# Toeplitz stage: loads into the lower and the upper 56 partitions on two queues

## The chip, the cores and the metric

The kernel runs on the eight cores of one Trainium2 chip; each core computes one image of the batch, with no exchange between them. A core has TensorE (PE in the profile), VectorE (DVE), ScalarE (ACT), GpSimd (POOL) and SyncE (SP), and 16 DMA engines that move data for all of them. The metric is the device time in microseconds of the slowest core.

## What is computed

The input is 8 x 56 x 56 x 192, and two layers follow each other, each with a group norm ahead of it and a residual around it. The change lies in the first, whose middle is this:

```python
qv = q * v
o1 = _toeplitz(qv.reshape(b * h, w, D1), a1).reshape(b, h, w, D1)
o2 = _toeplitz(jnp.transpose(qv, (0, 2, 1, 3)).reshape(b * w, h, D1), a2)
o2 = jnp.transpose(o2.reshape(b, w, h, D1), (0, 2, 1, 3))
out = p * (o1 + o2)
return out @ o_w.T + o_b
```

For each of the D1 = 576 channels, `_toeplitz` multiplies the 56 x 56 image by a 56 x 56 Toeplitz matrix, once along the rows and once along the columns. The second layer is a selective scan in four directions; nothing in it is touched.

## The kernel before

The kernel is a row of stages, each a block of its own with a barrier of all engines behind it: the first norm and the tables of the Toeplitz matrices, the projections (`mixer_projections`), the Toeplitz stage (`mixer_toeplitz`), the output projection (`mixer_out`), and then the scan's stages.

The projections write `q * v` to two DRAM tensors, `gated_w` and `gated_h`, one as the image and one as its transpose. The Toeplitz stage takes the 576 channels in DC = 6 portions of CP = 96, numbered k. For one channel both sums are one matrix product over 112 rows: the tile `left` holds the Toeplitz matrix in partitions 0 to 55 and the image in 56 to 111, the tile `right` the transposed image in 0 to 55 and the other Toeplitz matrix in 56 to 111. So each k needs four loads of 56 partitions with 56 x 96 numbers in each:

- `right[0:56]` from `gated_h` (lower),
- `left[56:112]` from `gated_w` (upper),
- `right[56:112]` from `tables`, through `windows` (upper),
- `left[0:56]` from `toeplitz` (lower).

There are two pairs of buffers, used in turn: even k have `ta_left` and `ta_right`, which the class `ToeplitzAhead` owns, odd k `tp_left` and `tp_right`. For k = 0 nearly all is loaded during the projections; only the last eight columns are left for the stage itself (`load_columns`, line 409).

SyncE issues the loads of k as soon as the products of k - 2 are done, `after(sp, summed, (k - 1) * NG)` in line 581, so at the stage's start those of k = 0 and 1, and then one k at a time. TensorE computes the products of k in NG = 6 groups of 16 channels (line 605); ahead of the first group it waits for the loads of this k, by the semaphores `image_in` and `matrices_in` (lines 596 and 598). ScalarE copies each group from its bank to the tile `tp_o` (line 638), a copy whose end frees the bank; there are two banks. With k = 1 to 4, TensorE turns what k - 1 gave, by 56 transposes behind the products of k (line 615), and VectorE multiplies it by `p` (line 648). With k = 5 the turning of k = 4 stands between the groups. Each engine's instructions run in the order in which the code writes them.

Of the kernel before, what the change touches and what calls it, by code (L numbers as in the profile page):

```python
# [17 lines left out]
SIDE = 56  # L18
# [11 lines left out]
DC = D1 // CP  # L30
LAGS = 2 * SIDE - 1
TOK = 2 * SIDE
# [55 lines left out]
def after(eng, sem, count):  # L88

    if count > 0:  # L90
        eng.wait_ge(sem, count)
# [297 lines left out]
def windows(table):  # L389

    return bass.AP(tensor=table.tensor, offset=table.offset, ap=[[CP, SIDE], [CP, SIDE], [1, CP]])


class ToeplitzAhead:
# [13 lines left out]
        eng.dma_start(self.left[0:SIDE], toeplitz[0]).then_inc(self.matrices_in, 16)  # L408

    def load_columns(self, eng, gated_w, gated_h, cols, sem):  # L410

        eng.dma_start(self.right[0:SIDE, cols], gated_h[0, :, cols]).then_inc(sem, 16)
        there = slice(SIDE - cols.stop, SIDE - cols.start)
        eng.dma_start(self.left[SIDE + there.start:SIDE + there.stop], gated_w[0, there]).then_inc(sem, 16)

# [141 lines left out]
def mixer_toeplitz(nc, p, ahead, gated_w, gated_h, tables, toeplitz, ident):  # L557


    with ExitStack() as ctx:  # L560
        S = Scope(nc, ctx, "tp")
        left, right = ([first, S.sb(n, [TOK, SIDE, CP])] for first, n in ((ahead.left, "left"), (ahead.right, "right")))

        UPPER = 64
        both = S.sb("o", [UPPER + SIDE, SIDE, CP])
        rows = lambda k: slice(k % 2 * UPPER, k % 2 * UPPER + SIDE)
        GC = 16
        PER = GC // 2
        NG = CP // GC
        op = [S.ps(f"op{i}", [SIDE, 2, 512]) for i in range(2)]  # L570
        NTP = 4
        tp = [S.ps(f"tp{i}", [CP, BLK]) for i in range(NTP)]
        matrices_in, image_in = S.sem2("matrices_in"), S.sem2("image_in")
        summed, o_ready, turned, gate = (S.sem(n) for n in ("summed", "o_ready", "turned", "gate"))
        block = ctx.enter_context(nc.Block())

        @block.sync
        def _(sp):
            for k in range(DC):

                after(sp, summed, (k - 1) * NG)
                s = k % 2
                if k == 0:
                    ahead.load_columns(sp, gated_w, gated_h, slice(ahead.COLUMNS, SIDE), image_in[s])
                else:
                    sp.dma_start(right[s][0:SIDE], gated_h[k]).then_inc(image_in[s], 16)
                    sp.dma_start(left[s][SIDE:TOK], gated_w[k]).then_inc(image_in[s], 16)
                    sp.dma_start(right[s][SIDE:TOK], windows(tables[0, k])).then_inc(matrices_in[s], 16)
                    sp.dma_start(left[s][0:SIDE], toeplitz[k]).then_inc(matrices_in[s], 16)

        @block.tensor
        def _(pe):
            def products(k, g):
                s, at = k % 2, k * NG + g
                if g == 0:
                    pe.wait_ge(image_in[s], (k // 2 + 1) * 32)
                    if k:
                        pe.wait_ge(matrices_in[s], (k + 1) // 2 * 32)
                    else:
                        pe.wait_ge(ahead.matrices_in, ahead.LOADS * 16)  # L600

                after(pe, o_ready, at - 1)
                for r in range(GC):
                    c = g * GC + r
                    ins = pe.matmul(op[at % 2][:, r // PER, r % PER * SIDE:(r % PER + 1) * SIDE], left[s][:, :, c], right[s][:, :, c], start=True, stop=True)  # L605
                ins.then_inc(summed, 1)

            def turn(k, blocks):
                pe.wait_ge(o_ready, (k + 1) * NG)
                for n in blocks:  # L610
                    at = k * NB + n

                    after(pe, gate, at - NTP + 1)
                    for j in range(COLS):
                        ins = pe.transpose(tp[at % NTP][:, j * SIDE:(j + 1) * SIDE], both[rows(k), n * COLS + j], ident[rows(k), rows(k)])  # L615
                    ins.then_inc(turned, 1)

            TURN = {2: range(0, 4), 4: range(4, NB)}  # L620
            for k in range(DC):
                for g in range(NG):
                    if k == DC - 1 and g in TURN:
                        turn(k - 1, TURN[g])
                    products(k, g)
                if 0 < k < DC - 1:
                    turn(k - 1, range(NB))
            turn(DC - 1, range(NB))

        @block.scalar  # L630
        def _(act):
            for k in range(DC):

                after(act, turned, (k - 1) * NB)
                for g in range(NG):
                    at = k * NG + g
                    act.wait_ge(summed, at + 1)
                    act.copy(both[rows(k), :, g * GC:(g + 1) * GC].rearrange("h w (t r) -> h t r w", t=2),  # L638
                             op[at % 2][:, :, 0:PER * SIDE].rearrange("h t (r w) -> h t r w", w=SIDE)).then_inc(o_ready, 1)

        @block.vector
        def _(dve):
            for k in range(DC):
                for n in range(NB):
                    at = k * NB + n
                    dve.wait_ge(turned, at + 1)
                    mine = p[:, k, n * BLK:(n + 1) * BLK]
                    dve.tensor_tensor(mine, tp[at % NTP][:], mine, ALU.mult).then_inc(gate, 1)  # L648
# [1285 lines left out]
```

## Time and profile before

| what | us |
|---|---|
| time, median of 3 runs | 1170.43 (1168.86 to 1171.6) |
| time of the profiled execution | 1163.4 |
| its span, core 4, the slowest | 1161.6 |
| spans of the other cores | 1149.3 to 1160.5 |
| TensorE busy | 942.5 (81%) |
| VectorE busy | 725.1 (62%) |
| GpSimd busy | 616.2 (53%) |
| ScalarE busy | 515.6 (44%) |
| SyncE's DMA queue (q1) | 167.37 MB, 56.4% of 16 engines |
| ScalarE's DMA queue (q10) | 0.29 MB, 0.1% of 16 engines |

The span goes from the first to the last instruction of one core; the time holds what lies around it too. Busy shares are means over stages with different limits, so they say little of the one stage that the change touches, which goes from about 188 to 350 us. A stage is read by its waits, and by the time from one k to the next.

### The profile page before, as it was taken

What the parts mean: (1) busy time and instruction counts of PE and PEld (TensorE: products, weight loads), DVE (VectorE), ACT (ScalarE), POOL (GpSimd) and SP (SyncE); (2) the same over time, 40 slices, a digit from 0 to 9 for tenths busy, and PEclk for the clock granted to TensorE, in tenths of its full rate; (3) what the DMA queues carried; (4) which work ended last, traced back from release to release, by engine and by line L of the source; (5) the groups of instructions that cost most, each with busy time, mean ns of one, the idle gap of its engine ahead of it and who ended that gap; (6) DMA issues with size and microseconds to landing.
All of it is one profiled execution on the core that took longest, in us unless ns stands there. A gap on an engine that the chain in (4) does not pass through costs nothing. (4 is left out here: it accounts for less than half of the span.)

```text
span 1161.6 us, 32487 instructions; the slowest of 8 cores (1149.3 to 1161.6 us)
## 1 busy us (share of the span) xinstructions
PE 942.5 (81%) x13046; PEld 830.5 (71%) x13046; DVE 725.1 (62%) x1345; ACT 515.6 (44%) x1251; POOL 616.2 (53%) x530
## 2 busy tenths in 40 slices
PE   2399996788886968999745999888999999991777
PEld 1377785788886855787645899788899888881554
DVE  2622220011125845879975799787899899994995
ACT  2144443333333315779743444333444444441554
POOL 2400000000004035674508999897999999993893
PEclk9999997788887979999876899897999999996799
DMA  9266787888803001344587355676754444416993
GB/s 191 83 191 188 190 203 167 186 186 182 188 19 89 1 8 64 99 132 142 153 229 172 108 143 140 185 212 165 202 149 134 129 125 136 128 53 166 248 266 94
DMA packets 139942, 169.72 MB, mean 146 GB/s; under 512 B 52465, under 2 KB 123409, under 8 KB 137858
## 3 DMA queue, kind: packets, MB, share of 16 engines
q1 hardware_dynamic: 139650, 167.37, 56.4%
q8 instruction: 104, 1.70, 0.7%
q14 instruction: 44, 0.36, 0.1%
q10 hardware_dynamic: 144, 0.29, 0.1%
HBM read 106.89 MB, written 67.95 MB: 151 GB/s over the span
## 5 line engine op out<-in xcount | busy, mean ns | idle before, releaser
L1523 ACT ACTIVATE sc_e<-sc_ps_diff 128x672 f32<-128x672 f32 x112 | 81.8, 730 | 231.1 <-PE sc_ps_diff L1438 231.1
L1475 PEld LDWEIGHTS sc_ps_yd<-sc_xdt,sc_m 64*56 64x56 f32 x5376 | 162.7, 131 | 15.5 <-issue 9.9
L1475 PE MATMUL sc_ps_yd<-sc_xdt,sc_m 64*56 64x32 f32 x5376 | 160.5, 214 | 9.4 <-issue 9.4
L1389 POOL TENSOR_TENSOR sc_w_high<-sc_u,sc_masks 128x672 fp32r<-128x672 f32 x112 | 147.3, 1315 | 12.9 <-PE sc_ps_diff L1438 10.5
L1389 POOL TENSOR_TENSOR sc_w_low<-sc_u,sc_masks 128x672 fp32r<-128x672 f32 x112 | 147.2, 1315 | 0.0
L108 POOL TENSOR_TENSOR mo_gl<-space,mo_gh 96x1344 fp32r<-96x1344 f32 x1 | 4.4, 4421 | 245.7 <-ACT mo_gh L690 245.7
L648 DVE TENSOR_TENSOR space<-tp_ps_tp,space 96x448 f32<-96x448 f32 x42 | 23.3, 613 | 152.7 <-PE tp_ps_tp L615 152.2
L1577 DVE TENSOR_TENSOR sc_m<-sc_e,sc_ps_misc 128x672 f32<-128x672 f32 x112 | 95.1, 849 | 21.8 <-ACT sc_e L1523 21.7
L638 ACT COPY tp_o<-tp_ps_op 56x896 f32<-56x896 f32 x36 | 59.4, 1650 | 104.6 <-PE tp_ps_op L605 104.6
L1438 PE MATMUL sc_ps_diff<-sc_w_high,sc_later_r 128*128 128x336 f32 x224 | 86.0, 388 | 19.0 <-POOL sc_w_low L1389 18.9
L1399 POOL TENSOR_TENSOR sc_kept<-sc_state,sc_ecum 128x384 f32<-128x384 f32 x112 | 94.5, 844 | 1.8 <-DVE sc_state L1592 1.6
L909 POOL TENSOR_TENSOR si_u<-si_u,si_part 128x448 f32<-128x448 f32 x56 | 66.6, 1189 | 52.2 <-ACT si_part L996 46.9
L1693 POOL TENSOR_TENSOR oi_skip<-oi_skip,so_y 112x768 f32<-112x768 f32 x28 | 72.9, 2603 | 14.0 <-DMA so_y<-y 11.7
L515 DVE TENSOR_TENSOR pr_xo<-pr_qv 112x576 f32<-112x576 f32 x28 | 21.3, 760 | 89.2 <-ACT pr_qv L550 80.8
L1438 PE MATMUL sc_ps_diff<-sc_w_low,sc_later_r 128*128 128x336 f32 x224 | 73.8, 333 | 0.0
L605 PE MATMUL tp_ps_op<-ta_right,ta_left 112*56 112x56 f32 x576 | 56.4, 277 | 18.8 <-DMA ta_left<-gated_w 10.0
L605 PE MATMUL tp_ps_op<-tp_right,tp_left 112*56 112x56 f32 x576 | 56.9, 278 | 16.4 <-issue 16.4
L1601 DVE TENSOR_TENSOR sc_y<-sc_ps_yd,sc_toff 128x384 f32<-128x384 f32 x112 | 61.6, 550 | 13.8 <-PE sc_ps_yd L1475 13.3
L605 PEld LDWEIGHTS tp_ps_op<-ta_right,ta_left 112*56 112x56 f32 x576 | 55.9, 190 | 19.3 <-DMA ta_left<-gated_w 10.3
L1570 DVE TENSOR_TENSOR sc_xdd<-sc_xdt,sc_ps_misc 128x384 f32<-128x384 f32 x112 | 62.2, 555 | 10.5 <-issue 0.4
L605 PEld LDWEIGHTS tp_ps_op<-tp_right,tp_left 112*56 112x56 f32 x576 | 56.2, 190 | 16.9 <-issue 16.7
L139 PE MATMUL pr_ps_qv<-mw_wh,pr_xh 128*112 128x384 f32 x168 | 59.4, 353 | 10.1 <-DVE pr_xh L108 8.3
(225 smaller groups left out, 2621.9 us busy)
## 6 DMA issues: line engine op xcount, KB each, us to landing
so_y<-y SPq DMA_DIRECT2D x56, 336.0 KB, 13.2
sc_u<-u SPq DMA_DIRECT2D x56, 224.0 KB
sc_u<-u SPq DMA_DIRECT2D x112, 112.0 KB
y<-sc_y SPq DMA_DIRECT2D x56, 168.0 KB
y<-sc_y SPq DMA_DIRECT2D x112, 84.0 KB
u<-space SPq DMA_DIRECT2D x16, 448.0 KB, 5.6
toeplitz<-tables SPq DMA_DIRECT2D x56, 126.0 KB
gated_w<-pr_xo SPq DMA_DIRECT2D x56, 126.0 KB
```

What stands on the lines that cost most here:

```text
L139: ins = pe.matmul(out, lhs, rhs, start=at == 0, stop=at == len(operands) - 1)
L605: ins = pe.matmul(op[at % 2][:, r // PER, r % PER * SIDE:(r % PER + 1) * SIDE], left[s][:, :, c], right[s][:, :, c], start=True, stop=True)
L909: pool.tensor_tensor(u[n % 2][:, 1], u[n % 2][:, 1], part[tap % NPART][:], ALU.add).then_inc(p_taps, 1)
L1389: ins = pool.tensor_tensor(part[P][:], per_head(record(n, r), SIDE), seen.unsqueeze(1).to_broadcast([128, HEADS, SIDE]), ALU.mult)
L1399: pool.tensor_tensor(both(kept[P]), both(state[P]), whole, ALU.mult).then_inc(kept_ready[P], 1)
L1438: ins = pe.matmul(diff_ps[:, half, 0:HH * SIDE], later_r[:], part[P][:, half * HH:(half + 1) * HH].rearrange("p h q -> p (h q)"), start=(p ...
L1475: ins = pe.matmul(yd_ps[half * HALF:half * HALF + SIDE, cols], m_[P][rows, h], xdt[P][rows, cols], start=True, stop=True)
L1523: act.activation(e[P][:].rearrange("p (t h) q -> p t (h q)", t=2), diff_ps[:, :, 0:HH * SIDE], ACT.Exp).then_inc(e_ready[P], 1)
L1570: dve.tensor_tensor(xdd[P][:].rearrange("p t (h c) -> p t h c", h=HEADS), halves(xdt[P]), to_the_end, ALU.mult).then_inc(xdd_ready[P], 1)
L1577: dve.tensor_tensor(m_[P][:], e[P][:], scored.unsqueeze(1).to_broadcast([128, HEADS, SIDE]), ALU.mult).then_inc(m_ready[P], 1)
L1601: dve.tensor_tensor(y[P][s][:, c % 2], yd_ps[:, 0:DI], toff[P][:], ALU.add).then_inc(y_ready[P], 1)
L1693: pool.tensor_tensor(mine, mine, ys[s][k][:], ALU.add).then_inc(part_sum, 1)
```

## The change

The loads into partitions 56 to 111 are issued by ScalarE instead of SyncE. `load_columns` is cut in two, a lower and an upper part. On ScalarE a function `load_high(k)` issues the upper loads of one k, behind the same count of `summed` that SyncE waits for. It is called for k = 0 ahead of the loop, and for k + 1 at the head of iteration k, ahead of that iteration's copies. In the projections, where `load_columns` is used as well, both parts are still issued by SyncE.

```diff
     def load_columns(self, eng, gated_w, gated_h, cols, sem):
-
+        self.load_columns_low(eng, gated_h, cols, sem)
+        self.load_columns_high(eng, gated_w, cols, sem)
+
+    def load_columns_low(self, eng, gated_h, cols, sem):
         eng.dma_start(self.right[0:SIDE, cols], gated_h[0, :, cols]).then_inc(sem, 16)
+
+    def load_columns_high(self, eng, gated_w, cols, sem):
         there = slice(SIDE - cols.stop, SIDE - cols.start)
         eng.dma_start(self.left[SIDE + there.start:SIDE + there.stop], gated_w[0, there]).then_inc(sem, 16)
...
                 after(sp, summed, (k - 1) * NG)
                 s = k % 2
                 if k == 0:
-                    ahead.load_columns(sp, gated_w, gated_h, slice(ahead.COLUMNS, SIDE), image_in[s])
+                    ahead.load_columns_low(sp, gated_h, slice(ahead.COLUMNS, SIDE), image_in[s])
                 else:
                     sp.dma_start(right[s][0:SIDE], gated_h[k]).then_inc(image_in[s], 16)
-                    sp.dma_start(left[s][SIDE:TOK], gated_w[k]).then_inc(image_in[s], 16)
-                    sp.dma_start(right[s][SIDE:TOK], windows(tables[0, k])).then_inc(matrices_in[s], 16)
                     sp.dma_start(left[s][0:SIDE], toeplitz[k]).then_inc(matrices_in[s], 16)
...
         @block.scalar
         def _(act):
+            def load_high(k):
+                s = k % 2
+                after(act, summed, (k - 1) * NG)
+                if k == 0:
+                    ahead.load_columns_high(act, gated_w, slice(ahead.COLUMNS, SIDE), image_in[s])
+                else:
+                    act.dma_start(left[s][SIDE:TOK], gated_w[k]).then_inc(image_in[s], 16)
+                    act.dma_start(right[s][SIDE:TOK], windows(tables[0, k])).then_inc(matrices_in[s], 16)
+
+            load_high(0)
             for k in range(DC):
+                if k + 1 < DC:
+                    load_high(k + 1)
 
                 after(act, turned, (k - 1) * NB)
                 for g in range(NG):
```

On SyncE, at the head of the Toeplitz stage, the loads of k = 0, 1 and 2 stood like this before (destination and source, then partitions x numbers in each):

```order
L412 DMA ta_right<-gated_h 56x768
L414 DMA ta_left<-gated_w 8x5376
L586 DMA tp_right<-gated_h 56x5376
L587 DMA tp_left<-gated_w 56x5376
L588 DMA tp_right<-tables 56x5376
L589 DMA tp_left<-toeplitz 56x5376
L586 DMA ta_right<-gated_h 56x5376
L587 DMA ta_left<-gated_w 56x5376
L588 DMA ta_right<-tables 56x5376
L589 DMA ta_left<-toeplitz 56x5376
```

At the same place SyncE now has these (with the line numbers of the edited code):

```order
L415 DMA ta_right<-gated_h 56x768
L591 DMA tp_right<-gated_h 56x5376
L592 DMA tp_left<-toeplitz 56x5376
L591 DMA ta_right<-gated_h 56x5376
L592 DMA ta_left<-toeplitz 56x5376
```

The two upper loads of each k have gone from between the two lower ones, which now follow each other directly.

On ScalarE, where 36 copies stood in a row in this stage, the first three portions now read so (the numbers of a copy are partitions x 16 channels x 56):

```order
L419 DMA ta_left<-gated_w 8x5376
L641 DMA tp_left<-gated_w 56x5376
L642 DMA tp_right<-tables 56x5376
L653 COPY tp_o<-tp_ps_op 56x16x56 x6
L641 DMA ta_left<-gated_w 56x5376
L642 DMA ta_right<-tables 56x5376
L653 COPY tp_o<-tp_ps_op 56x16x56 x6
L641 DMA tp_left<-gated_w 56x5376
L642 DMA tp_right<-tables 56x5376
```

The upper loads of k + 1 stand between the last copy of k - 1 and the first copy of k; ahead of the copies of k = 5 there are none.

## Rows read from the trace of the kernel before

**Rows 1.** Head of the page: the slowest core's span.
```profile
span 1161.6 us, 32487 instructions; the slowest of 8 cores (1149.3 to 1161.6 us)
```

**Rows 2.** Waits, 188 to 350 us: waiter, releaser, total us, times, longest.
```profile
DVE space L648 <- PE tp_ps_tp L615: 152.2, 7, 61.9
ACT tp_o L638 <- PE tp_ps_op L605: 104.6, 36, 12.7
...
PE tp_ps_op L605 <- issue: 25.2, 5, 7.8
...
PE tp_ps_op L605 <- DMA ta_left<-gated_w: 10.0, 1, 10.0
```

**Rows 3.** Timeline of TensorE: start, us, instructions, in brackets the idle time before.
```profile
194.19 18.81 PE L605 MATMUL tp_ps_op<-ta_right,ta_left 112*56 112x56 f32 x192 [9.97 <-DMA ta_left<-gated_w]
220.76 18.78 PE L605 MATMUL tp_ps_op<-tp_right,tp_left 112*56 112x56 f32 x192 [7.75 <-issue]
239.47 2.97 PE L615 MATMUL tp_ps_tp<-kernel_ident,tp_o 56*96 56x56 f32 x56
246.87 18.78 PE L605 MATMUL tp_ps_op<-ta_right,ta_left 112*56 112x56 f32 x192 [4.43 <-issue]
...
273.88 18.77 PE L605 MATMUL tp_ps_op<-tp_right,tp_left 112*56 112x56 f32 x192 [5.33 <-issue]
...
299.96 18.77 PE L605 MATMUL tp_ps_op<-ta_right,ta_left 112*56 112x56 f32 x192 [4.41 <-issue]
...
324.95 6.39 PE L605 MATMUL tp_ps_op<-tp_right,tp_left 112*56 112x56 f32 x64 [3.31 <-issue]
```

**Rows 4.** Timeline of SyncE's queue and of ScalarE, 188 to 225 us.
```profile
188.42 0.32 SPq L412 DMA_DIRECT2D ta_right<-gated_h  x1
...
190.35 0.52 SPq L589 DMA_DIRECT2D tp_left<-toeplitz  x1
...
213.03 0.31 SPq L586 DMA_DIRECT2D ta_right<-gated_h  x1
213.04 1.65 ACT L638 COPY tp_o<-tp_ps_op 56x896 f32<-56x896 f32 x1 [1.45 <-PE tp_ps_op L605]
...
224.12 1.65 ACT L638 COPY tp_o<-tp_ps_op 56x896 f32<-56x896 f32 x1 [9.43 <-PE tp_ps_op L605]
```

**Rows 5.** DMA issues, 180 to 360 us: count, KB each.
```profile
tp_right<-gated_h SPq DMA_DIRECT2D x3, 1176.0 KB
...
ta_right<-gated_h SPq DMA_DIRECT2D x1, 168.0 KB
ta_left<-gated_w SPq DMA_DIRECT2D x1, 168.0 KB
```

**Rows 6.** Stretches of 26 us: us, busy by engine, clock, DMA share, GB/s.
```profile
194.00:220.00 26.00, 18.81 (x192) 18.65 (x192) 0.00 (x0) 9.88 (x6) 0.00 (x0) 0.76 0.88 185
246.00:272.00 26.00, 21.68 (x248) 21.49 (x248) 3.81 (x7) 9.91 (x6) 0.00 (x0) 0.89 0.89 186
```

**Rows 7.** Stretches of 2 us, one half alone: upper, then lower to lower.
```profile
204.00:206.00 2.00, 2.00 (x24) 2.00 (x23) 0.00 (x0) 1.40 (x1) 0.00 (x0) 1.00 0.94 191
217.00:219.00 2.00, 0.00 (x0) 0.00 (x0) 0.00 (x0) 0.00 (x0) 0.00 (x0) 0.50 1.11 226
```

**Rows 8.** Stretches of 2 us at crossings: lower to upper, then upper to lower.
```profile
198.00:200.00 2.00, 2.00 (x24) 2.00 (x23) 0.00 (x0) 1.23 (x1) 0.00 (x0) 0.58 0.67 172
224.00:226.00 2.00, 2.00 (x23) 2.00 (x23) 0.00 (x0) 1.65 (x1) 0.00 (x0) 0.50 0.69 172
...
211.00:213.00 2.00, 2.00 (x21) 1.84 (x20) 0.00 (x0) 0.59 (x1) 0.00 (x0) 1.00 0.74 172
237.00:239.00 2.00, 2.00 (x24) 2.00 (x23) 0.00 (x0) 1.12 (x1) 0.00 (x0) 1.00 0.74 169
```

**Rows 9.** One us at the kernel's start, loads into 128 partitions.
```profile
4.00:5.00 1.00, 0.00 (x0) 0.00 (x0) 0.00 (x0) 0.00 (x0) 0.00 (x0) 1.00 1.04 323
```

## The prediction

> **What bounds the kernel now.** I first read the head of the page: the profiled execution has a span of 1161.6 us [rows 1], and its time was 1163.4 us. The change touches one stage only, the Toeplitz stage, so I looked next at who waits for whom between 188 and 350 us [rows 2]. ScalarE's copies wait 104.6 us for TensorE, VectorE is far behind them, and TensorE itself waits: 10.0 us once for a transfer, and 25.2 us in five waits whose releaser the view can only call "issue". The timeline of TensorE shows where these five stand [rows 3]: ahead of the first product of k = 1 (7.75 us), 2 (4.43), 3 (5.33), 4 (4.41) and 5 (3.31). At that place the program waits for `image_in` and `matrices_in` and nothing else, so "issue" here is a wait for transfers. TensorE's own work per k is 18.78 us of products and 2.97 us of turning, 21.75 us together, while the starts of k = 1 to 5 lie 26.11, 27.01, 26.08 and 24.99 us apart, 104.2 us in sum.
>
> What takes 26 us is seen in the transfers. Each k loads four times 1176.0 KB [rows 5], which is 4.82 MB. Over stretches of 26 us the core moves 185 and 186 GB/s at DMA shares of 0.88 and 0.89 [rows 6]; 4.82 MB at 185 GB/s is 26.0 us, the period. A share of 0.88 is 14 of 16 engines, and 56 rows divide evenly over 14: fourteen engines never rest and two have nothing. So the stage is bound by transfers, with TensorE 4.3 us per k behind them.
>
> Are the fourteen at their limit? I divide the GB/s of a stretch by its share and by 16, which gives the rate of one engine while it has a packet. Where all of them write one half, it is 191/(0.94 x 16) = 12.7 GB/s, and 12.7 again (226/(1.11 x 16)) where the queue passes from one lower transfer to the next [rows 7]. The source changes in both stretches (from `gated_w` to `tables`, from `toeplitz` to `gated_h`), the half does not. Where the queue passes from lower to upper, and for 2 us some engines write one half and some the other, it is 16.0 and 15.6; where it passes from upper to lower, 14.5 and 14.3 [rows 8]. The engines themselves go faster too: a load into all 128 partitions gave 323/(1.04 x 16) = 19.4 GB/s each [rows 9]. So what is short is a way into one half of the partitions, and one queue in order fills one half at a time.
>
> **The change, part by part.** The bytes, the packets, the waits' counts and the buffers stay. Of 22 loads in the stage, 11 move to ScalarE's queue: the last columns of `gated_w` for k = 0 and five times two loads.
>
> *The rate.* With two queues the first pair in each k is `gated_h` beside `gated_w`, the second `toeplitz` beside `tables`: just the pairs that meet at the crossings. No row shows two queues at work, so I bound their rate. From below: a crossing's rate held throughout, 15.8 for the first pair (14 engines: 221 GB/s) and 14.4 for the second (202 GB/s); 2.41 MB at each is 10.9 + 11.9 = 22.8 us per k. From above: the 19.4 of the load into all partitions, 272 GB/s, 17.7 us, and then TensorE's 21.75 us is the period. Below nothing: engines in step on one half, 12.7 x 14 = 178 GB/s, 27.1 us, which is worse than now since even the crossings are lost. I take 221 GB/s for both pairs, 21.8 us, near the lower of the two good ends: a crossing has equal shares of both halves for only a part of its 2 us, so a lasting mix should do at least as well.
>
> *k = 1.* Now the loads are issued from 188.42 on [rows 4] and the products start at 220.76, 32.3 us later, of which 5.16 MB (4.82 and the two remainders of 168.0 KB [rows 5]) at 185 GB/s are 27.9; start and landing take the other 4.4. At 221 GB/s: 23.4 + 4.4 = 27.8, a start at 216.2 and 4.6 us saved. TensorE has been free since 213.0.
>
> *k = 2 to 5.* The period becomes the longer of 21.8 (transfers) and 21.75 (TensorE): 4 x 21.8 = 87.2 in place of 104.2, 17.0 us saved.
>
> *ScalarE.* Its issues stand behind the last copy of the k before. Their wait, for `summed`, is the one that this copy has just passed, so nothing new is waited for; but the copy takes 1.65 us from 213.04, where SyncE issued at 213.03 [rows 4]. Upper loads so start 1.7 us later than lower ones. Where the previous load still runs this costs nothing; where the queues have run dry, one half alone runs for 1.7 us at 178 instead of 221 GB/s, 0.33 us. I count 0.4 for each of four loads, 1.6 us lost. The two issues themselves take 0.3 to 0.5 us each and stand ahead of the six copies of the next k. The first of these comes 3.4 us after its products start, and these start no earlier than 2.97 us of turning after the last copy began; ScalarE is free again some 2.5 us after that moment, so about 3.8 us cover it. Without that cover, 0.8 us per k would delay the copy that frees the products' banks. SyncE's wait stays where it is and has two issues behind it instead of four.
>
> *k = 0.* Its remainders stand first in both queues; products start at 194.19 as before, give or take 0.5 us, which I count as nothing. The granted clock has no price here: 24 products run in 2.00 us at 0.58 [rows 8] as at 1.00 [rows 7].
>
> *Sum.* 4.6 + 17.0 - 1.6 = 20.0 us. The stage's last loads are over by 324 us; behind them TensorE works without transfers, and the next stage begins behind a barrier, so the shift reaches the end whole. 1163.4 - 20.0 = 1143.4 us for an execution like the profiled one. The three timed runs have a median of 1170.4, 7.0 above it; the same saving gives 1150.4 us.
>
> [...]
>
> **The rivals.**
>
> *The queues mix only in part.* Each engine takes packets of the two queues in turn, and nothing makes one engine write low while another writes high. If half of the time they are in step, the rate is between 12.7 and 15.8, 14.25 x 14 = 200 GB/s: 24.1 us per k saves 7.8, k = 1 starts at 218.6 and saves 2.1, 9.9 in all, 1160.5 us. For it speaks that all fourteen start together; against it, that engines are already spread at the crossings. [...]
>
> *No change.* The crossings are quick for another reason and the two queues only share what one had: 1170.4 us. Against it speak the two stretches of [rows 7], where the source changes without any gain.
>
> *In step: slower.* All fourteen engines alternate low, high, low, high together. Then one half is always written by all, at 178 GB/s: 27.1 us per k, 4 x 1.0 lost, and k = 1 at 5.16/0.178 = 29.0 instead of 27.9, 1.1 lost. 5.1 us slower, 1175.5. It decides where the rate over a k falls under the present 185 GB/s, 13.2 per engine. For it: each engine has the same number of equal packets in both queues, so engines in step have no cause to leave it.
>
> **How the numbers follow.** The forecast has 0.58: its own range goes from 1145.5 (TensorE the bound throughout: 7.7 at k = 1, 17.2 behind it, 24.9 saved) to 1155.5 (22.8 us per k: 3.5 + 13.0 - 1.6 = 14.9 saved). Mixing in part 0.18 (1157 to 1167), no change 0.10, in step 0.14. A measurement of this kernel can tell about 0.2%, 2.3 us. Faster: 0.58 + 0.18 = 0.76; same 0.10; slower 0.14. The range that leaves out the case in step and little else is 1144 to 1170.
>
> **What would show it.** In the page after, the second hardware queue (q10), which now moves 0.29 MB, should carry 12.2 MB more (ten loads of 1176.0 KB and one of 168.0). In the stage, stretches of 22 us should have over 210 GB/s, and the engines' rate should stand above 15 throughout, not at crossings only; if it stays at 12.7, the engines are in step; if near 14.2, they mix in part. The waits ahead of k = 2 to 5 should be under 1 us and that of k = 1 about 3 us, with starts 21.8 to 22.2 us apart. The copies on ScalarE should follow their products as now. The forecast fails if two queues share an engine in a way that crossings in one queue do not show, or if all eight cores together cannot read 221 GB/s each at the same time, which no row here has them do in this stage.

## The result, and the profile after

The changed kernel is faster, by a little over 1%. Its time is 1155.59 us (median of four runs, 1151.5 to 1176.43) beside 1169.64 (1162.23 to 1171.6) of the kernel before on the same chip. In the run of 1176.43 us the cores of one die had a clock of 0.823 to 0.843 and spans of 1165.9 to 1174.6 us, those of the other 0.915 to 0.921 and 1139.6 to 1144.3; such runs are left out of the ratios here and below (without it the median is 1153.48). The ratio is 0.9884, with a 95% interval of 0.9844 to 0.9924, which on 1169.6 us is 8.9 to 18.2 us saved, 13.6 in the middle. The prediction was 1150.4, with 20.0 us saved. The profiled executions took 1163.4 us before and 1153.48 after; the slowest core of the latter is core 7.

The page's head and its two DMA queues answer to [rows 1] and to the small table ahead of the prediction:

```profile
span 1151.7 us, 32487 instructions; the slowest of 8 cores (1132.8 to 1151.7 us)
...
q1 hardware_dynamic: 138934, 155.15, 51.1%
q10 hardware_dynamic: 860, 12.51, 4.1%
```

ScalarE's queue (q10) has gone from 0.29 to 12.51 MB, 12.22 more, and SyncE's (q1) has lost as much. The columns are packets, MB and the share of 16 engines.

The waits between 180 and 350 us (waiter, releaser, total us, times, longest) answer to [rows 2]:

```profile
DVE space L663 <- PE tp_ps_tp L618: 136.4, 7, 55.5
ACT tp_o L653 <- PE tp_ps_op L608: 88.8, 36, 14.3
...
PE tp_ps_op L608 <- DMA ta_left<-gated_w: 11.6, 1, 11.6
...
PE tp_ps_op L608 <- issue: 8.0, 3, 5.7
```

TensorE's waits for the loads of k = 1 to 5 are 8.0 us in three places, where they were 25.2 us in five. Where they stand shows in the timeline of TensorE on core 7 (start, length, instructions, idle time before), which answers to [rows 3]:

```profile
196.53 18.80 PE L608 MATMUL tp_ps_op<-ta_right,ta_left 112*56 112x56 f32 x192 [11.58 <-DMA ta_left<-gated_w]
215.16 18.75 PE L608 MATMUL tp_ps_op<-tp_right,tp_left 112*56 112x56 f32 x192
233.84 2.97 PE L618 MATMUL tp_ps_tp<-kernel_ident,tp_o 56*96 56x56 f32 x56
242.45 18.77 PE L608 MATMUL tp_ps_op<-ta_right,ta_left 112*56 112x56 f32 x192 [5.65 <-issue]
...
264.06 18.81 PE L608 MATMUL tp_ps_op<-tp_right,tp_left 112*56 112x56 f32 x192
...
287.67 18.91 PE L608 MATMUL tp_ps_op<-ta_right,ta_left 112*56 112x56 f32 x192 [1.91 <-issue]
...
309.89 6.39 PE L608 MATMUL tp_ps_op<-tp_right,tp_left 112*56 112x56 f32 x64 [0.41 <-issue]
```

k = 1 starts directly behind k = 0, with no wait at all: 18.6 us after it, where it was 26.6. k = 2 waits 5.65 us, longer than before the change. k = 3 does not wait, k = 4 and 5 little. The starts lie 18.6, 27.3, 21.6, 23.6 and 22.2 us apart. From the start of k = 0 to that of k = 5 this is 113.4 us; core 4 before took 130.8. Over the eight cores it is 112.7 to 116.9 (mean 114.9) after and 129.5 to 130.8 (mean 130.1) before, so the stage gave back 15.2 us. This length, 0 to 5 below, is the measure of the experiments, since it holds nothing but the stage; the start of a k is read on each core as in the view above.

The DMA stretches of the same core (us, busy time by engine, clock, DMA share, GB/s) answer to [rows 6 to 8]:

```profile
198.00:200.00 2.00, 2.00 (x24) 2.00 (x23) 0.00 (x0) 0.09 (x1) 0.00 (x0) 0.50 0.83 301
208.00:210.00 2.00, 2.00 (x23) 2.00 (x23) 0.00 (x0) 0.82 (x1) 0.00 (x0) 1.00 0.87 312
212.00:214.00 2.00, 2.00 (x24) 2.00 (x22) 0.00 (x0) 1.65 (x1) 0.00 (x0) 1.00 0.00 0
...
214.00:216.00 2.00, 2.00 (x23) 2.00 (x23) 0.00 (x0) 0.63 (x1) 0.00 (x0) 1.00 0.04 8
...
217.00:237.00 20.00, 19.80 (x231) 19.58 (x230) 2.53 (x5) 9.91 (x7) 0.00 (x0) 1.00 0.88 209
266.00:284.00 18.00, 18.00 (x199) 17.91 (x198) 0.57 (x2) 9.32 (x6) 0.00 (x0) 1.00 0.91 231
```

There are two rates here. The load of k = 1 runs at 301 to 312 GB/s, 22.7 and 22.4 GB/s for each busy engine (301/(0.83 x 16), 312/(0.87 x 16)). It is over by 212 us, and then both queues are empty for some 4 us, since the load of k = 2 can only be issued when the products of k = 0, which read the same buffers, are done (they end at 215.3, and the issue is at 215.37). That load, started from empty queues, runs at 209 GB/s, 14.8 for each engine.

The packet records of the two traces show what differs; a packet of 21.5 KB is one row of one partition, and after the change its queue tells its half (q1 lower, q10 upper). First the number of engines, which the prediction read from the share of 0.88 alone: before the change, on core 4, between 13 and 15 rows are under way in 99.7% of the time from 194 to 220 us (mean 13.95) and in 99.9% from 246 to 272 (mean 14.01), exactly 14 in 84% and 89%. So fourteen of the 16 engines never rest and two have nothing, and the 56 rows of a load are four to an engine. The records name no engine; rows that follow each other without a gap I take as one engine's. In the load of k = 1 the engines form two groups, of eight and six, and while one writes a lower row the other writes an upper one (from 198 to 200 us eight rows of one queue stand beside six of the other in 72% of the time): a row takes about 0.95 us (22.6 GB/s). Eight engines at 22.6 are 181 GB/s, about the 178 (14 x 12.7) that all fourteen reach in one half: a half takes no more than before, but both are filled at every moment. In the load of k = 2 all fourteen start between 216.5 and 217.1 us and go lower, upper, lower, upper together (227 of the 235 steps from one row to the next change the queue): a row takes 1.46 us (14.7 GB/s). In the kernel before, where all engines write one half, it took 1.69 us (12.7). An engine has 16 such rows per k, 16 x 1.46 = 23.4 us. As the engines neither begin nor end together, the rows of this load run from 216.5 to 241.2, 24.7 us, and with 1.1 us from the issue to the first row and 1.2 from the last row to the products that is the 27.1 us from 215.37 to 242.45.

The issues, which answer to [rows 4]:

```profile
215.37 0.31 SPq L591 DMA_DIRECT2D ta_right<-gated_h  x1
...
215.37 1.65 ACT L653 COPY tp_o<-tp_ps_op 56x896 f32<-56x896 f32 x1 [1.45 <-PE tp_ps_op L608]
215.38 0.34 ACTq L641 DMA_DIRECT2D ta_left<-gated_w  x1
```

ScalarE issues its load 0.01 us after its last copy has begun, not after it has ended. Upper and lower loads are issued together, 0.01 us apart, at k = 2 to 5 alike.

**The explanation that I put to the test:** what is short is the way into one half, and two queues help because both halves are then under way; how much depends on whether the engines write the halves in opposite step (22.6 GB/s each) or in step (14.7). **The rivals:** a second queue is quick in itself, whatever it writes; or the quick load of k = 1 has to do with its place at the stage's head and not with the step.

### The profile page after: what moved, and what is told of

Read it like the earlier page. It is cut to its first block and busy times, and to the rows that moved or that the text cites. A ratio compares the mean times of both kernels' runs of the same rounds, so it can differ in the third digit from the quotient of the medians.

```text
span 1151.7 us, 32487 instructions; the slowest of 8 cores (1132.8 to 1151.7 us)
## 1 busy us (share of the span) xinstructions
PE 947.4 (82%) x13046; PEld 834.8 (72%) x13046; DVE 722.6 (63%) x1345; ACT 516.0 (45%) x1251; POOL 613.1 (53%) x530
## 3 DMA queue, kind: packets, MB, share of 16 engines
q10 hardware_dynamic: 860, 12.51, 4.1%
## 5 line engine op out<-in xcount | busy, mean ns | idle before, releaser
L1592 DVE TENSOR_TENSOR sc_m<-sc_e,sc_ps_misc 128x672 f32<-128x672 f32 x112 | 95.1, 849 | 20.8 <-ACT sc_e L1538 20.7
L1453 PE MATMUL sc_ps_diff<-sc_w_high,sc_later_r 128*128 128x336 f32 x224 | 85.8, 387 | 18.9 <-POOL sc_w_low L1404 18.8
L1708 POOL TENSOR_TENSOR oi_skip<-oi_skip,so_y 112x768 f32<-112x768 f32 x28 | 69.8, 2491 | 20.3 <-DMA so_y<-y 18.6
L608 PE MATMUL tp_ps_op<-ta_right,ta_left 112*56 112x56 f32 x576 | 56.5, 277 | 19.1 <-DMA ta_left<-gated_w 11.6
L1114 DVE SCALAR_TENSOR_TENSOR si_ps_c<-space,sw_cw,si_ps_c 128x448 f32<-128x448 f32 x112 | 66.9, 681 | 1.0 <-PE si_ps_c L962 1.0
L1471 PE MATMUL sc_ps_os<-sc_state,sc_bct 64*64 64x192 f32 x896 | 66.2, 368 | 0.7 <-DVE sc_state L1607 0.7
## 6 DMA issues: line engine op xcount, KB each, us to landing
so_y<-y SPq DMA_DIRECT2D x56, 336.0 KB, 13.2
```

What stands on the lines that cost most here:

```text
L1114: ins = dve.scalar_tensor_tensor(out=out, in0=window(k, n, tap), scalar=weight(k, tap), in1=out, op0=ALU.mult, op1=ALU.add)
L1453: ins = pe.matmul(diff_ps[:, half, 0:HH * SIDE], later_r[:], part[P][:, half * HH:(half + 1) * HH].rearrange("p h q -> p (h q)"), start=(p ...
L1471: ins = pe.matmul(off_ps[part(d), half], bct[n % AHEAD][part(half), 1 - half, part(d)], state[P][part(half), d], start=True, stop=True)
L1592: dve.tensor_tensor(m_[P][:], e[P][:], scored.unsqueeze(1).to_broadcast([128, HEADS, SIDE]), ALU.mult).then_inc(m_ready[P], 1)
L1708: pool.tensor_tensor(mine, mine, ys[s][k][:], ALU.add).then_inc(part_sum, 1)
```

## The experiments

**Two queues, one half at a time.** `left[56:112]` goes back to SyncE and `left[0:56]` to ScalarE, so that the two queues load a lower part each and then an upper part each.

```diff
-                    sp.dma_start(left[s][0:SIDE], toeplitz[k]).then_inc(matrices_in[s], 16)
+                    sp.dma_start(left[s][SIDE:TOK], gated_w[k]).then_inc(image_in[s], 16)
...
-                    act.dma_start(left[s][SIDE:TOK], gated_w[k]).then_inc(image_in[s], 16)
+                    act.dma_start(left[s][0:SIDE], toeplitz[k]).then_inc(matrices_in[s], 16)
```

> Two queues as in the changed kernel, but both carry the same half at the same time: SyncE issues gated_h (lower) and then gated_w (upper), ScalarE toeplitz (lower) and then tables (upper). If what is short is the way into one half, the rate falls back to 175 to 190 GB/s and the products of k = 5 start 128 to 135 us after those of k = 0 (130.8 before, 113.4 after the change). If a second queue is what helps, whatever it carries, they start 112 to 117 us after them.

0 to 5 is 127.9 to 129.3 us, nearly as before the change (129.5 to 130.8). One run took 1172.99 us, beside 1168.27 to 1181.74 in six of the kernel before. Two stretches of 26 us on core 3:

```profile
227.00:253.00 26.00, 23.12 (x266) 22.93 (x265) 3.81 (x7) 9.90 (x6) 0.00 (x0) 0.83 0.86 190
253.00:279.00 26.00, 21.72 (x252) 21.53 (x250) 3.81 (x7) 9.90 (x6) 0.00 (x0) 0.83 0.88 185
```

The rate is about that of the kernel before (185 and 186). So a second queue alone gives nothing, and the first rival is out. Which tensors are read at the same time has changed along with the halves; the last experiment pairs them anew.

**The load of k = 1 from empty queues.** Both engines wait for the image columns of k = 0 before they issue the loads of k = 1. The remainders of k = 0 have then left the queues, and nothing else is changed.

```diff
+                if k == 1:
+                    sp.wait_ge(image_in[0], 32)
...
+                if k == 1:
+                    act.wait_ge(image_in[0], 32)
```

> Both queues wait for the remainders of k = 0 before they issue the loads of k = 1, so that all 14 engines begin k = 1 at once, as they do for k = 2. If k = 1 ran at 300 GB/s because eight engines had one packet more than the others and so wrote the other half, its loads now run at 200 to 215 GB/s, and its products start 24 to 27 us after those of k = 0 (18.6 after the change). If the loads of k = 1 are quick for another reason, they stay near 300 GB/s, end some 17 to 18 us after their issue, and the products start at most 21 us after those of k = 0.

k = 1 starts 27.4 to 28.6 us after k = 0 on seven cores and 25.2 on one, where the changed kernel has 18.6 to 18.9. The timeline of TensorE on core 1:

```profile
196.81 18.81 PE L610 MATMUL tp_ps_op<-ta_right,ta_left 112*56 112x56 f32 x192 [12.29 <-DMA ta_left<-gated_w]
224.68 18.77 PE L610 MATMUL tp_ps_op<-tp_right,tp_left 112*56 112x56 f32 x192 [9.06 <-issue]
```

And its transfers:

```profile
199.00:219.00 20.00, 16.62 (x172) 16.46 (x171) 0.00 (x0) 9.88 (x6) 0.00 (x0) 0.93 0.90 207
```

The load of k = 1 is issued 5.7 us later (at 196.78 on this core, where core 7 of the changed kernel has 191.08), which puts the starts a little past the 24 to 27 us that I expected. But its rate has gone from 301 to 207 GB/s, that of k = 2 in the changed kernel, and in the packet records all fourteen engines now go lower, upper, lower, upper together, with 1.46 to 1.51 us a row: the same queues and halves, and only the step is another. So the head of the stage is not quick in itself. What makes it quick is what stands ahead in the queues: the remainder of `gated_w` for k = 0 has eight partitions, so eight engines have one more row to write than the other six, and fall out of step with them. The records of the changed kernel on core 7 show it: eight upper rows start from 191.75 to 192.70 us, six lower ones from 192.78 to 192.87, and eight lower ones only from 195.71 to 195.92. One run took 1158.33 us; 0 to 5 is 112.1 to 121.3.

**Out of step on purpose, two queues.** The first lower load of each k is cut into 8 and 48 columns, the first upper load into 8 and 48 partitions, to give some engines a lead at each k. (Here and below, the counts of the semaphores that TensorE waits for follow the number of transfers.)

```diff
+                    for cols in (slice(48, SIDE), slice(0, 48)):
+                        sp.dma_start(right[s][0:SIDE, cols], gated_h[k, :, cols]).then_inc(image_in[s], 16)
...
+                    for part in (slice(0, 8), slice(8, SIDE)):
+                        act.dma_start(left[s][SIDE + part.start:SIDE + part.stop], gated_w[k, part]).then_inc(image_in[s], 16)
```

> Every k begins as k = 0 does: SyncE's first lower load is cut into 8 columns and 48, ScalarE's first upper load into 8 partitions and 48, so that eight engines have an upper packet more at the start and the two groups write different halves. If the step of the engines decides, the loads of every k run at 270 to 310 GB/s, TensorE waits nowhere, the products of k = 5 start 105 to 108 us after those of k = 0, and the time is 7 to 10 us under that of the changed kernel, 1.6 to 2.2% under that of the kernel before. If the step is not what sets the rate, or the cut does not part the engines, k = 2 to 5 stay as they are: 112 to 117 us, 0.8 to 1.5% under the kernel before.

This missed. The time is 1154.89 us (1151.26 to 1161.02), the ratio to the kernel before 0.9835 [0.9765, 0.9904], which is not to be told from the changed kernel's; 0 to 5 is 113.1 to 120.6. Two stretches on core 0, for the loads of k = 1 and 2:

```profile
198.00:216.00 18.00, 15.45 (x160) 15.29 (x159) 0.00 (x0) 9.88 (x6) 0.00 (x0) 0.97 0.92 234
222.00:240.00 18.00, 18.00 (x203) 17.91 (x202) 0.94 (x2) 9.69 (x6) 0.00 (x0) 0.91 0.80 208
```

k = 1, which had been in opposite step by itself, has lost it (234 GB/s; its start is now 20.7 to 25.1 us after that of k = 0), and k = 2 has gained none. Why the lead is lost the run does not show. It is not that the engines start from empty queues: on this core some engine writes at every moment from 190 to 309 us.

**One queue, halves in turn, in pieces of 14 neighbours.** If only the halves count, SyncE's queue alone should do, with each load cut into pieces that go to the lower and the upper half in turn.

```diff
...
+                    for n in range(0, SIDE, 14):
+                        low, high, part = slice(n, n + 14), slice(SIDE + n, SIDE + n + 14), slice(n, n + 14)
+                        sp.dma_start(right[s][low], gated_h[k, part]).then_inc(image_in[s], 16)
+                        sp.dma_start(left[s][high], gated_w[k, part]).then_inc(image_in[s], 16)
...
```

The other two loads of a k are cut in the same way, and ScalarE issues none.

> All loads on SyncE's queue as before, but in pieces of 14 partitions, lower and upper in turn, so that each engine writes low, high, low, high from one queue. If the halves decide and not the number of queues, the rate is that of two queues in step, 195 to 215 GB/s, the products of k = 5 start 112 to 120 us after those of k = 0, and the time is 0.7 to 1.5% under that of the kernel before. If the second queue is needed, the rate stays at 185 GB/s, the products of k = 5 start 128 to 133 us after those of k = 0, and the time is that of the kernel before or more, for 32 issues of 0.3 to 0.5 us in each k.

A k has 16 issues, not the 32 of the expectation. The time is 1245.17 us (1234.51 to 1261.08), ratio 1.0556 [1.0434, 1.0678], and 0 to 5 is 176 to 212 us. Stretches of 40 us on core 2:

```profile
197.00:237.00 40.00, 14.08 (x144) 13.84 (x142) 0.00 (x0) 8.34 (x6) 0.00 (x0) 0.67 0.87 101
240.00:280.00 40.00, 21.92 (x248) 21.58 (x248) 3.81 (x7) 9.89 (x6) 0.00 (x0) 0.71 0.89 102
```

Fourteen engines are busy as before (0.87 and 0.89 of 16, and 14 rows under way in 94% of the first stretch and 91% of the second) and move little over half as much: a row takes 2.68 us in the first stretch and 2.64 in the second, by the median. This says nothing on one queue against two, because a second thing was changed with it: the fourteen engines now write fourteen neighbouring partitions. In a load of 56 they are, by my estimate, four partitions apart, since 56 rows over fourteen engines are four to an engine; the records do not name the partition.

**One queue, halves in turn, every fourth partition.** The same number of transfers, with pieces whose 14 partitions lie four apart.

```diff
...
+                    for n in range(4):
+                        sp.dma_start(right[s][n:SIDE:4], gated_h[k, n::4]).then_inc(image_in[s], 16)
+                        sp.dma_start(left[s][SIDE + n:TOK:4], gated_w[k, n::4]).then_inc(image_in[s], 16)
+                    for n in range(4):
+                        sp.dma_start(left[s][n:SIDE:4], toeplitz[k, n::4]).then_inc(matrices_in[s], 16)
+                        sp.dma_start(right[s][SIDE + n:TOK:4], window[n::4]).then_inc(matrices_in[s], 16)
...
```

> All loads on SyncE's queue, lower and upper pieces of 14 partitions in turn as in the experiment with one queue, but a piece takes every fourth partition, so that the 14 engines write partitions as far apart as they do in a load of 56. If the number of queues does not matter and the pieces of adjacent partitions were slow for their closeness alone, the rate is that of two queues in step, 200 to 215 GB/s, and the products of k = 5 start 113 to 121 us after those of k = 0, 0.7 to 1.5% under the kernel before. If one queue cannot use both halves at once, the rate is 185 GB/s or less and they start 128 us or more after them. If it was the number of transfers (16 in each k) that made the pieces slow, the rate stays near 115 GB/s.

1150.69 us (1150.43 to 1152.19), ratio 0.9874 [0.9832, 0.9917]; 0 to 5 is 111.0 to 114.8 (mean 113.2). The load of k = 2 on core 5, and TensorE's wait for it:

```profile
217.00:237.00 20.00, 20.00 (x231) 19.91 (x230) 1.69 (x4) 10.76 (x7) 0.00 (x0) 1.00 0.86 211
```

```profile
216.00 18.75 PE L613 MATMUL tp_ps_op<-tp_right,tp_left 112*56 112x56 f32 x192
242.38 18.77 PE L613 MATMUL tp_ps_op<-ta_right,ta_left 112*56 112x56 f32 x192 [4.73 <-issue]
```

The signature is that of the changed kernel: k = 1 at once, k = 2 some 5 us late, 211 GB/s. With 16 transfers in each k as in the last run, the rate is 211 GB/s and not 101. So it was the neighbours, and not the number of transfers, that made that run slow, and one queue that goes from half to half does as much as two. The second queue of the change is a means of having both halves under way, and no more.

**The same, with a lead of eight rows from k = 2 on.** One upper piece of eight partitions stands ahead of the others; the six that are left of its piece come last.

```diff
+                    eight = left[s][SIDE:SIDE + 32:4], gated_w[k, 0:32:4]
+                    if k > 1:
+                        sp.dma_start(*eight).then_inc(image_in[s], 16)
...
```

> As the experiment with pieces of every fourth partition, and in each k from 2 on one upper piece of eight partitions goes first, so that eight engines have one packet more in front and write high while the other six write low (for k = 1 the remainder of k = 0 does that already). If opposite step is what gave 300 GB/s at k = 1 of the changed kernel, each k now loads at 270 to 310 GB/s, in 16 to 18 us, TensorE waits at most 1 us ahead of any k, the products of k = 5 start 105 to 108 us after those of k = 0, and the time is 1.8 to 2.4% under that of the kernel before. If the engines fall back into step, or step does not set the rate, they start 113 to 121 us after them.

1147.89 us (six runs from 1139.5 to 1174.15), ratio 0.9836 [0.9795, 0.9877]; 0 to 5 is 106.0 to 111.8 (mean 110.3), 2.9 us less than without the lead. This misses the 105 to 108 that I expected of opposite step, and it is not the 113 to 121 of engines in step either. On core 5 a row takes 1.2 to 1.4 us in the middle, between the two steps; on cores 0, 1 and 3 from 1.03 to 1.46. The median row from 216 to 300 us is 1.15 (core 1) to 1.35 us (core 2), and 0.95 on no core. On core 1 the starts behind k = 1 lie 21.6 to 22.5 us apart, on the others the load of k = 2 is still waited for (core 5):

```profile
216.33 18.75 PE L622 MATMUL tp_ps_op<-tp_right,tp_left 112*56 112x56 f32 x192
242.33 18.81 PE L622 MATMUL tp_ps_op<-ta_right,ta_left 112*56 112x56 f32 x192 [4.36 <-DMA ta_left<-gated_w]
```

The lead helped a little here, 2.9 us, and brought no lasting opposite step (0.95 us a row) about behind k = 1. By the time alone it is not to be told from the changed kernel, whose interval (next) overlaps.

**The changed kernel again,** beside the two before on the same chip, to see how far its quick k = 1 is a matter of chance. No edit.

> The changed kernel once more, beside the others on the same chip: the products of k = 5 start 112 to 117 us after those of k = 0 and the time is 0.8 to 1.6% under that of the kernel before. If the two groups of engines at k = 1 came about by accident, k = 1 now waits 3 to 9 us on some or all cores; if the remainder of k = 0 brings them about, it waits on none.

1150.99 us (1146.85 to 1157.52, six runs), ratio 0.9878 [0.9843, 0.9914]; 0 to 5 is 111.5 to 116.2 (mean 114.1). k = 1 starts 18.6 to 19.1 us after k = 0 on every core, and k = 2 then 24.3 to 28.4 us later. So the opposite step at the head of the stage is no accident of one execution.

**The left tile in one transfer.** If step is the trouble, a transfer that spans both halves should be free of it. The projections and the table stage write into one tensor, `lefts`, with the Toeplitz matrices in rows 0 to 55 and the image in rows 56 to 111. The left tile is one transfer of 112 partitions, over all 16 engines (on core 6 sixteen of its rows for k = 2 start between 214.55 and 214.82 us, and 16 are under way in 93% of the time from 215 to 222); the right tile comes in pieces as above, all on SyncE's queue.

```diff
...
+                    sp.dma_start(left[s][:], lefts[k]).then_inc(matrices_in[s], 16)
+                    for n in range(4):
+                        sp.dma_start(right[s][n:SIDE:4], gated_h[k, n::4]).then_inc(image_in[s], 16)
+                        sp.dma_start(right[s][SIDE + n:TOK:4], window[n::4]).then_inc(matrices_in[s], 16)
...
+    lefts = d("lefts", (DC, TOK, SIDE, CP))
+    toeplitz, gated_w = lefts[:, 0:SIDE], lefts[:, SIDE:TOK]
```

> The projections and the table stage write gated_w and toeplitz into one DRAM tensor, lefts, the Toeplitz matrices in rows 0 to 55 and the image in rows 56 to 111, so that each left tile of k = 1 to 5 comes in one transfer of 112 partitions, which is 16 engines with 7 partitions each and both halves at all times, whatever step the engines are in. The two parts of the right tile follow in pieces of every fourth partition, lower and upper in turn; all on SyncE's queue. If what is left of the cost is that fourteen engines write the halves in step (about 205 GB/s) and two have nothing, the left tile's 2.41 MB run at nearly the 310 GB/s of the load into all partitions, 7.8 us, the right's at 205, 11.8 us, and with 2.3 us of start and landing the loads of a k take some 22 us from issue to first product, under the 24.8 us at which TensorE alone would set the pace: products of k = 5 start 105 to 108 us after those of k = 0, 21.6 to 22 us per k from k = 2 on, and the ratio to the kernel before is 0.978 to 0.983. If a transfer over both halves is no faster than two that run side by side, they stay at 111 to 115 us and the ratio at 0.987. Writing into the joined tensor should cost the stages ahead nothing, since the runs of 384 bytes that they write stay; if it does cost, their end moves and the ratio with it, but not the time from k = 0 to 5.

1143.62 us (1141.8 to 1147.95, six runs), ratio 0.9802 [0.977, 0.9835]: faster than the kernel before, and than the changed one, whose repeated interval (on another chip, against the kernel before there) begins at 0.9843. 0 to 5 is 107.5 to 108.8 (mean 108.1). TensorE on core 6:

```profile
194.76 18.80 PE L611 MATMUL tp_ps_op<-ta_right,ta_left 112*56 112x56 f32 x192 [10.54 <-DMA ta_left<-lefts]
213.39 18.75 PE L611 MATMUL tp_ps_op<-tp_right,tp_left 112*56 112x56 f32 x192
...
237.75 18.77 PE L611 MATMUL tp_ps_op<-ta_right,ta_left 112*56 112x56 f32 x192 [2.71 <-issue]
...
259.35 18.81 PE L611 MATMUL tp_ps_op<-tp_right,tp_left 112*56 112x56 f32 x192
...
280.99 18.80 PE L611 MATMUL tp_ps_op<-ta_right,ta_left 112*56 112x56 f32 x192
```

From k = 2 on the starts are 21.6 us apart: TensorE never waits again. Only k = 2 is late, on this core by 2.7 us: between the issue of its load and its products TensorE has one run of products and one turning, 21.7 us, and for every later k two turnings, 24.7. The stretches of core 6, the left tile and then the right one:

```profile
214.00:223.00 9.00, 9.00 (x96) 9.00 (x95) 0.00 (x0) 4.65 (x4) 0.00 (x0) 1.00 1.01 265
223.00:236.00 13.00, 12.04 (x151) 11.81 (x149) 3.30 (x7) 6.50 (x4) 0.00 (x0) 1.00 0.93 213
259.00:268.00 9.00, 9.00 (x98) 8.94 (x96) 1.89 (x4) 3.29 (x2) 0.00 (x0) 1.00 1.02 265
```

The left tile comes at 265 GB/s, not at the 310 expected, the right one at 213 as in the other kernels. From issue (213.60) to product the load of k = 2 takes 24.2 us and not 22, and 0 to 5 ends just past the 105 to 108 that I expected. The spans ahead of the stage have not moved: k = 0 starts between 194.6 and 200.1 us, as before (193.1 to 201.4).

This run also pairs the tensors anew: `toeplitz` with `gated_w` in one transfer, `gated_h` with `tables` in the pieces. Both pairs go to both halves, and both move more than the 185 GB/s of one half, so it is the halves that count and not which tensors are read together.

## Why the prediction came out as it did

The direction and the mechanism held: the stage was bound by transfers, fourteen engines were held by the way into one half, and having both halves under way freed them. The time was 5.2 us above the forecast, just past the forecast's own upper end of 1155.5 (3.1 above by the 1153.48). That it came so near is in part luck: k = 1 gave 3.4 us more than its term and k = 2 to 5 gave 5.9 less, and the quick k = 1 came of a step between the engines that no part of the prediction foresaw. The terms, one by one:

- **The bound.** Right for the kernel before: 185 GB/s with 14 rows under way in the mean. After the change k = 3 runs at TensorE's pace (21.6 us), but k = 2, 4 and 5 still wait for transfers; with the left tile in one transfer all behind k = 2 run at TensorE's pace.
- **What is short is a way into one half.** Right, and it was the step that carried the prediction: two queues on one half gave 185 to 190 GB/s, one queue on both gave 211.
- **The rate, 221 GB/s throughout.** Mis-sized on both sides. It is 301 to 312 in the load of k = 1, above the bound of 272 that I had set from a load into all partitions [rows 9], and 209 where the load starts from empty queues. A crossing [rows 8] was a poor stand-in for both: in the packet records a row takes 1.3 to 1.5 us there, for the 2 us that it lasts.
- **k = 1, 4.6 us saved.** Too small: 26.6 to 18.6 us from start to start, 8.0 saved (25.5 to 18.7 in the mean over the cores, 6.9).
- **k = 2 to 5, 17.0 saved.** Too large, and this is the step that failed. The prediction put the period as the longer of 21.8 (transfers) and 21.75 (TensorE). On core 7 the starts of k = 1 to 5 are 94.7 us apart in sum, where core 4 had 104.2: 9.5 saved (8.4 in the mean over the cores), and less the 1.6 for ScalarE I had counted on 15.4. The larger part of what is missing is the rate. In the packet records the rows of these four loads run from 216.5 to 308.8, 92.3 us, with 0.35 us in between in which no engine writes:

```profile
216.50:308.80 92.30, 84.74 (x970) 84.12 (x970) 13.07 (x25) 40.13 (x25) 0.00 (x0) 0.93 0.85 210
```

  That is 23.1 us for each load, at 210 GB/s and not 221: 92.3 where I had 87.2, 5.1 more. The other part is that the queues run dry ahead of k = 2, from 212.4 to 216.5. Its load is issued 0.2 us after the products of k = 1 began and needs 1.1 us to its first row, and the products of k = 5 begin 1.1 us behind the last one: 2.4 us that the prediction charged only to k = 1. Less the 1.6 us that ScalarE did not cost, these are the 5.9 us between 15.4 and 9.5.

  How the waits fall follows from what TensorE has to cover a load. At k = 2 it is one run of products and one turning, 21.7 us against 27.1 from issue to product, so it waits some 5.4 us (5.65 in the row). The load of k = 3 stands in the queues behind that of k = 2 and has its last row at 263.1, when TensorE is just through with its turning (264.1). The loads of k = 4 and 5 are issued at 261.26 and 282.90, while the one before still runs (to 263.1 and 286.5), so their waits of 1.91 and 0.41 are mainly the rate's: the last rows of k = 3, 4 and 5 lie 23.4 and 22.3 us apart, and TensorE alone needs 21.6.
- **ScalarE late by 1.7 us, 1.6 lost.** Not there. ScalarE's transfer did not wait for its running copy: 215.38 against 215.37.
- **ScalarE's issues delay no copy.** Right: the copies follow their products at the same 1.45 us of idle time as in the row above.
- **k = 0.** Right to leave out; its start is 193.2 to 197.7 us over the cores and was 193.1 to 201.4.
- **The stage's gain reaches the end whole.** Not shown more closely than the measurement allows: 15.2 us in the stage, 8.9 to 18.2 in the time. The profiled pair alone differs by 9.9 us, with 3 us more behind the stage in the mean over cores (802.1 where it was 799.0), a scatter that the runs of one kernel show as well.

Of the rivals, "no change" fell with the ratio. "In step: slower" was half right: from empty queues all engines do alternate in step, but a row in step takes 1.46 us and not the 1.69 of one half alone, so the rate is 14.7 per engine and above the 13.2 from which that rival decides. "Mix only in part" had a rate of 200 GB/s and came near what a load from empty queues shows (209), but by another mechanism, and it had no quick k = 1; the measured time lies about halfway between it (1160.5) and the forecast. Two streams into opposite halves moved 13% more than one (209 against 185 GB/s) where they were in step and 63% more (301) where they were opposite. In the traces the transfer of 112 partitions had 265 GB/s in both stretches shown, more than the two halves in step (209) but less than the two in opposite step (301).

Of the marks set down beforehand, q10's 12.2 MB more came (12.22). Of the four stretches of 22 us from 216 to 304, which have 205, 219, 208 and 219 GB/s, two miss the mark of 210; the engines' rate stays above the 12.7 of one half but is 14.8 and not 15 in the load of k = 2. Waits under 1 us came at k = 3 and 5 but not at k = 2 (5.65) and 4 (1.91), and the wait of 3 us at k = 1 was none.

Left open: why fourteen engines on one half need 1.69 us a row and in step 1.46, and 2.68 on fourteen neighbouring partitions; why those that start from empty queues stay in step although nothing in the program ties them together; and why a lead that is built in does not hold. The runs show all of this and explain none of it.

## What to carry to other kernels

Where loads fill part of the partitions, divide GB/s by the busy share of the DMA engines: a low rate at a full share, here 12.7 GB/s for each of fourteen busy engines, can mean, as here, a shortage of ways into the memory. Pieces that go to the lower and the upper partitions in turn will test that; here they brought 211 GB/s where one half had 185, but 101 when the partitions of a piece were neighbours. If it is so, the destination has to be spread, by one transfer over both halves if the data can be laid out so (265 GB/s here), or else by pieces in turn; a second queue is only one way to get there (209 in step, 301 in opposite step). When a transfer's price is put into a loop, taking the longer of transfer and compute was safe here only while the queue stayed full: ahead of k = 2, where it ran dry, the start and the landing lay open as well, 1.1 and 1.2 us. A rate read from a short stretch, where one transfer passes into the next, held for that stretch alone: 16.0 GB/s an engine in the 2 us of a crossing, and with two queues 14.8 or 22.7.

## What the runs showed of the hardware

- The rate of one DMA engine with rows of 21.5 KB was 12.7 GB/s with all fourteen on one half (the kernel before), 14.7 alternating between the halves in step, and 22.6 in opposite step, the last two with the same queues and instructions (k = 2 and k = 1 of the changed kernel).
- A load of 56 partitions had 14 rows under way in the mean (the kernel before, 13.95 and 14.01 in two stretches of 26 us), one of 112 partitions 16 (the left tile in one transfer, 16.1 from 215 to 222 us).
- Fourteen engines on pieces of fourteen neighbouring partitions moved 101 GB/s, on pieces of every fourth partition 211.
- One transfer over 112 partitions moved 265 GB/s with sixteen engines, 16.4 each, less than the 301 of fourteen engines in opposite step.
- ScalarE issued a transfer while its own copy ran, 0.01 us after the copy began, at k = 2 to 5 alike.
